# Dense projection and cross query: unmasked operands with difference weights, masked operands on GpSimd

### Which function is being tuned?

```python
vm = expert_mask(token_type_ids)[..., None]          # per position: vision (True) or language
...
ctx = ctx.transpose(0, 2, 1, 3).reshape(b, l, H)      # self-attention's result, b=16, l=100, H=512
attn_out = jnp.where(vm, ctx @ v_dense, ctx @ l_dense)
hidden_states = residual + attn_out
ci = rms_norm(hidden_states, ln_post_cross_w)
cq = heads(ci @ cq_w, NH, CHD)                        # 512 -> 256
```

### What does the change do?

In the dense products the language weights now take the unmasked context and the vision weights are replaced by vision minus language, which take the context multiplied by the vision mask. The high parts of the context are made by ScalarE and the low parts by VectorE, straight from `ctx`, with no masking. GpSimd multiplies both parts by the vision mask into one buffer `xv`. VectorE makes the weight differences. The query's operands are made straight from the hidden state. The weights have eight SBUF buffers and come in the order language, query, vision; the squares have four buffers; dense and query operands take three sets in turn; the products have eight PSUM banks, where they had six. The order of operations on ScalarE and VectorE is written out anew; TensorE's turns stay.

```diff
-        tmp = bank[0:2]
+        SLOTS = 8
...
-        x = many(2, "x", [P, 2, 2, KT, G], F32R)
-        c = sbuf(st, "c", [P, 2, KT, G], F32R)
-        sq, rstd, scaled = many(2, "sq", [P, G]), many(2, "rstd", [P, G]), many(2, "scaled", [P, G])
+        x = many(3, "x", [P, 2, KT, G], F32R)
+        xv = sbuf(st, "xv", [P, 2, KT, G], F32R)
+        sq, rstd, scaled = many(KT, "sq", [P, G]), many(2, "rstd", [P, G]), many(2, "scaled", [P, G])
...
-        place = {u: (2 + n % 6, n // 6 + 1) for n, u in enumerate(uses)}
+        place = {u: (n % 8, n // 8 + 1) for n, u in enumerate(uses)}
+        language, vision, queries = (0, 2, 4, 6), (1, 3, 5, 7), (8, 9)
+        loads = [language[0], language[1], language[2], language[3], queries[0], queries[1], *vision]
...
             def _(pe):
                         with pe.If(has_v[g] != 0):
-                            pe.wait_ge(w_low, 2 * n + 2)
-                            products(acc, 2 * n + 1, ("dense", g, 1), False, True, n == 0).then_inc(ready[b], 1)
+                            pe.wait_ge(w_low, split[vision[n]])
+                            for kt in range(KT):
+                                if n == 0:
+                                    pe.wait_ge(masked, 2 * (KT * g + kt + 1))
+                                ins = product(acc, vision[n], kt, xv[:, 0, kt, :], xv[:, 1, kt, :], False, kt == KT - 1)
+                            ins.then_inc(ready[b], 1)
...
             def _(act):
+                def context_high(g):
+                    free_set("dense", g)
                     for kt in range(KT):
+                        act.activation(by_position(operand("dense", g, 0, kt)), context(g, kt), ACT.Copy).then_inc(high_u, 1)
+
+                def query_high(g):
+                    free_set("cq", g)
+                    for kt in range(KT):
                         b, m = place["dense", g, kt]
                         act.wait_ge(taken[b], m)
...
+                        act.activation(sq[kt][:, :], hidden(g, kt), ACT.Square).then_inc(squared, 1)
+                    for kt in range(KT):
+                        act.activation(operand("cq", g, 0, kt), hidden(g, kt), ACT.Copy, scale=wcol[:, W_CROSS + kt:W_CROSS + kt + 1]).then_inc(high_c, 1)
...
+                split_high(language[0])
+                context_high(0)
+                for j in loads[1:4]:
                     split_high(j)
+                context_high(1)
+                for j in loads[4:]:
+                    split_high(j)
+                query_high(0)
+                context_high(2)
+                query_high(1)
+                rms(0)
+                store_high(0)
+                context_high(3)
+                query_high(2)
+                rms(1)
+                store_high(1)
...
+            @block.gpsimd
+            def _(pool):
                 for g in range(NG):
                     if g:
+                        pool.wait_ge(*done("dense", g - 1))
+                        pool.wait_ge(masked, 2 * KT * g)
+                    for kt in range(KT):
+                        pool.wait_ge(low_u, KT * g + kt + 1)
+                        for part in range(2):
+                            pool.tensor_tensor(xv[:, part, kt, :], operand("dense", g, part, kt).bitcast(F32), is_v[:, g * G:g * G + G],
+                                               ALU.mult).then_inc(masked, 1)
...
             def _(dve):
+                def set_apart(n):
...
+                    dve.tensor_tensor(raw[s][:, :], raw[s][:, :], raw[l][:, :], ALU.subtract).then_inc(w_apart, 1)
+
+                def context_low(g):
+                    for kt in range(KT):
+                        dve.wait_ge(high_u, KT * g + kt + 1)
+                        hi = operand("dense", g, 0, kt)
+                        dve.tensor_tensor(by_position(operand("dense", g, 1, kt)), context(g, kt), by_position(hi).bitcast(F32),
+                                          ALU.subtract).then_inc(low_u, 1)
...
+                def query_low(g):
                     for kt in range(KT):
-                        round_low(("cq", g, 0, kt))
+                        dve.wait_ge(high_c, KT * g + kt + 1)
+                        hi = operand("cq", g, 0, kt)
+                        dve.scalar_tensor_tensor(out=operand("cq", g, 1, kt), in0=hidden(g, kt), scalar=wcol[:, W_CROSS + kt:W_CROSS + kt + 1],
+                                                 in1=hi.bitcast(F32), op0=ALU.mult, op1=ALU.subtract).then_inc(low_c, 1)
...
+                split_low(language[0])
+                context_low(0)
+                for j in loads[1:4]:
                     split_low(j)
+                context_low(1)
+                for j in loads[4:6]:
+                    split_low(j)
+                for n in range(KT):
+                    set_apart(n)
+                for j in loads[6:]:
+                    split_low(j)
+                add_residual(0)
+                query_low(0)
+                context_low(2)
+                add_residual(1)
+                query_low(1)
+                invert(0)
+                open_query(0)
+                context_low(3)
+                add_residual(2)
+                query_low(2)
+                invert(1)
+                open_query(1)
...
```

More of the change, by code:

```diff
@@ L124, in build @@
                     end_stage()
-                dense_chain(nc, sem, sbuf, d, big, q_rows, q_parts, hT, is_v, is_l, con, wcol, flag, ps, ones)
+                dense_chain(nc, sem, sbuf, d, big, q_rows, q_parts, hT, is_v, con, wcol, flag, ps, ones)
                 end_stage()
@@ L1586, in mlp_chain, with dense_chain @@
     return g_parts
-def dense_chain(nc, sem, sbuf, d, big, ctx, q_parts, hT, is_v, is_l, con, wcol, flag, ps, ones):
+def dense_chain(nc, sem, sbuf, d, big, ctx, q_parts, hT, is_v, con, wcol, flag, ps, ones):
     RB = KT * P
     SCALE = 1.0 / float(np.sqrt(CHD))
+    SLOTS = 8
     bank = [ps[:, i, 0:G] for i in range(8)]
-    tmp = bank[0:2]
     with ExitStack() as st:
@@ L1595, in many @@
             return [sbuf(st, f"{name}{i}", shape, dt) for i in range(n)]
-        raw = many(2, "raw", [P, RB])
+        raw = many(SLOTS, "raw", [P, RB])
         whi = [big[:, 1, j * RB:(j + 1) * RB] for j in range(10)]
         wlo = [big[:, 1, (10 + j) * RB:(11 + j) * RB] for j in range(7)] + [big[:, 0, 4 * N + j * RB:4 * N + (j + 1) * RB] for j in range(3)]
-        x = many(2, "x", [P, 2, 2, KT, G], F32R)
-        c = sbuf(st, "c", [P, 2, KT, G], F32R)
-        sq, rstd, scaled = many(2, "sq", [P, G]), many(2, "rstd", [P, G]), many(2, "scaled", [P, G])
+        x = many(3, "x", [P, 2, KT, G], F32R)
+        xv = sbuf(st, "xv", [P, 2, KT, G], F32R)
+        sq, rstd, scaled = many(KT, "sq", [P, G]), many(2, "rstd", [P, G]), many(2, "scaled", [P, G])
         turns = [("dense", 0), ("dense", 1), ("cq", 0), ("dense", 2), ("cq", 1), ("dense", 3), ("cq", 2), ("cq", 3)]
+        order = {turn: n for n, turn in enumerate(turns)}
         uses = []
@@ L1609, in dense_chain @@
             uses += [(k, g, n) for n in range(KT if k == "dense" else 2)]
-        place = {u: (2 + n % 6, n // 6 + 1) for n, u in enumerate(uses)}
[L1612 to L1619, removed]
+        place = {u: (n % 8, n // 8 + 1) for n, u in enumerate(uses)}
+        language, vision, queries = (0, 2, 4, 6), (1, 3, 5, 7), (8, 9)
+        loads = [language[0], language[1], language[2], language[3], queries[0], queries[1], *vision]
+        slot = {j: (n, 1) for n, j in enumerate(loads[:SLOTS])}
+        slot.update({vision[2]: (slot[queries[0]][0], 2), vision[3]: (slot[queries[1]][0], 2)})
+        split = {j: n + 1 for n, j in enumerate(loads)}
+        w_high, w_low, w_apart, high_u, low_u, masked, high_c, low_c, squared, summed, inverse, q_high, q_low = (
+            sem(n) for n in ("w_high", "w_low", "w_apart", "high_u", "low_u", "masked", "high_c", "low_c", "squared", "summed", "inverse",
+                             "q_high", "q_low"))
+        w_loaded = [sem("w_loaded") for _ in range(SLOTS)]
         ready, taken = [sem("ready") for _ in range(8)], [sem("taken") for _ in range(8)]
-        def made_count(q):
-            n = sum(r[0] == q[0] for r in pieces[:number[q] + 1])
-            return (made if q[0] == "dense" else made_a), n
         def done(k, g):
@@ L1629, in done, with operand, context @@
             return ready[b], m
-        def operand(q, part):
-            k, g, e, kt = q
-            return x[g % 2][:, e, part, kt, :] if k == "dense" else c[:, part, kt, :]
+        def operand(k, g, part, kt):
+            return x[order[k, g] % 3][:, part, kt, :]
         def by_position(ap):
             return ap.rearrange("p (s b) -> p s b", b=B)
+        def context(g, kt):
+            return ctx[:, kt, :, g * GP:g * GP + GP].rearrange("p b s -> p s b")
         def hidden(g, kt):
@@ L1648, in batch_major, with before_set @@
             return ap.rearrange("p (s b) -> p b s", b=B)
+        def before_set(k, g):
+            t = order[k, g] - 3
```

(164 more changed lines are left out.)

6 lines of the change are left out of this document (removed).

### Where does the old version spend its time?

How to read it: one execution, slowest core, us unless ns; L and a number is a source line. 1 busy time by engine, 2 the same in 40 slices (tenths; PEclk the granted TensorE clock), 3 DMA queues, 4 the chain that set the end, 5 groups by cost and what they waited for, 6 DMA issues and landing times. The chain is left out here.

```text
span 1503.1 us, 24550 instructions
## 1 busy us (share of the span) xinstructions
PE 1247.6 (83%) x8848; PEld 1157.4 (77%) x8848; DVE 878.3 (58%) x1279; ACT 639.9 (43%) x1403; POOL 410.9 (27%) x507
## 2 busy tenths in 40 slices
PE   4898979996757479999988568998999999665895
PEld 2888979996647368878776458997999999654895
DVE  7898646666664626666655576678533243254665
ACT  4332137774432335556544344443333232332762
POOL 0321234440000333333310244455223331231011
PEclk9899989997778659999998789999999999789898
DMA  4222200001000597876750213323322221343101
GB/s 162 71 85 71 72 6 0 0 0 43 28 1 0 140 199 193 191 210 172 198 151 11 73 43 113 123 87 101 99 72 84 64 78 43 100 128 105 55 23 66
DMA packets 68887, 129.95 MB, mean 86 GB/s; under 512 B 22840, under 2 KB 41372, under 8 KB 67244
## 3 DMA queue, kind: packets, MB, share of 16 engines
q1 hardware_dynamic: 66668, 122.50, 29.6%
q10 hardware_dynamic: 2112, 5.95, 1.3%
HBM read 100.80 MB, written 27.62 MB: 85 GB/s over the span
## 5 line engine op out<-in xcount | busy, mean ns | idle before, releaser
L1243 PE MATMUL ps<-x,whi 128*128 128x400 f32 x944 | 253.5, 348 | 18.1 <-DVE wlo L1475 9.8
L1243 PEld LDWEIGHTS ps<-x,whi 128*128 128x128 f32 x944 | 177.3, 191 | 19.9 <-DVE wlo L1475 10.4
L1038 DVE TENSOR_REDUCE neg_max<-ps 100x2 f32<-100x722 f32 x128 | 116.3, 908 | 130.2 <-PE ps L911 130.1
L1475 DVE TENSOR_TENSOR wlo<-raw,whi 128x1024 fp32r<-128x1024 f32 (+3 forms) x66 | 83.6, 1268 | 169.2 <-ACT whi L1331 169.2
L270 PE MATMUL ps<-big 128*128 128x400 f32 x720 | 149.4, 366 | 31.5 <-DVE big L432 23.6
L270 PEld LDWEIGHTS ps<-big 128*128 128x128 f32 x720 | 136.2, 199 | 37.1 <-issue 22.7
L1243 PE MATMUL ps<-x,wlo 128*128 128x400 f32 x472 | 163.7, 347 | 0.0
L1243 PE MATMUL ps<-big,whi 128*128 128x400 f32 x504 | 139.6, 353 | 20.6 <-POOL big L1427 17.2
L1331 ACT ACTIVATE whi<-raw 128x1024 fp32r<-128x1024 f32 (+3 forms) x82 | 74.3, 907 | 150.1 <-PE ps L1243 117.3
L1243 PEld LDWEIGHTS ps<-big,whi 128*128 128x128 f32 x504 | 95.0, 192 | 24.4 <-issue 17.6
L639 ACT ACTIVATE probs<-ps,neg_max 100x100 f32<-100x100 f32 x256 | 84.3, 345 | 23.5 <-DVE neg_max L652 22.5
(11 more groups left out here) (227 smaller groups left out, 2898.6 us busy)
## 6 DMA issues: line engine op xcount, KB each, us to landing
raw<-in_w_gu SPq DMA_DIRECT2D x44, 512.0 KB, 3.6
big<-cross_k SPq DMA_DIRECT2D x16, 1086.0 KB, 7.8
raw<-in_w_qkv SPq DMA_DIRECT2D x48, 256.0 KB, 2.6
cross_k<-k_hi SPq DMA_DIRECT2D x32, 362.0 KB, 6.3
raw<-in_w_down SPq DMA_DIRECT2D x16, 384.0 KB, 3.1
mem<-in_ctx_rows ACTq DMA_DIRECT2D x16, 363.0 KB
ctx_raw<-in_ctx_t SPq DMA_DIRECT2D x16, 362.0 KB, 4.6
cross_k<-k_lo SPq DMA_DIRECT2D x16, 362.0 KB, 6.1
```

The costliest lines, as they stand in the source:

```text
L1038: dve.tensor_reduce(neg_max[m % 2][:, 2 * pp:2 * pp + 2], sc[0:S, :, 0:M], AX_X, ALU.max, negate=True).then_inc(maxed, 1)
L1243: ins = pe.matmul(acc, w[j % 3][:, c:c + P], v[:, kt, cols], start=start and kt == kts[0] and n == 0, stop=stop and kt == kts[-1] and n == ...
L1475: dve.tensor_tensor(wlo[j % 3][:, 0:R], raw[j % 2][:, 0:R], whi[j % 3][:, 0:R].bitcast(F32), ALU.subtract).then_inc(w_low_v, 1)
```

### What were the times without the change?

| | |
|---|---|
| median of 3 runs | 1495.29 us (1495.19 to 1499.52) |
| the profiled execution | 1504.85 us, span 1503.1 us |
| mean granted TensorE clock | 0.911 |
| busy share of the span: PE, PEld, DVE, ACT, POOL | 83%, 77%, 58%, 43%, 27% |
| the stage of the change | 356.4 to 502.7 us of the span |

### What did the forecast say?

The prediction took TensorE to bound the dense and query stage: 86 us of work plus 5, 11 and 3 us gave 105 instead of 146, 41 us less. It expected 1455 us for the kernel, between 1444 and 1471.

### What happened to the run time?

The edit saved 3.1% of the run time.

The changed kernel takes 1450.18 us (median of 4 runs, 1447.61 to 1457.05) against 1496.66 us (median of 4) for the kernel before: ratio 0.9694, 95% interval 0.9657 to 0.9732, 46.5 us less by the medians. The profiled execution took 1447.61 us, span 1445.8 us, granted clock 0.927.

The account below looks back on a forecast made before the run.

Parts of the forecast that it names:

- TensorE's own work, 86 us: Dense and query stage: 336 products 67 us, sums of squares 15 us, small closing products an estimated 4 us.
- 5 until the first product: Start of the dense and query stage: an estimated 5 us before TensorE's first product.
- 11 for low clock and waits: Dense and query stage: an estimated 11 us of TensorE's low clock and leftover waits.
- 15 us: TensorE's sums of squares in the stage: 15 us, taken from the profile of the kernel before.
- VectorE would lose 29 us of work: VectorE in the stage: roughly 46 - 14 = 32 us less work, reduced by 3 us for weight differences.
- 900 ns: Price of each rounded copy on ScalarE and each subtraction with one permuted input, four of each per group.
- the way to the other side: GpSimd products and VectorE subtractions slow each other in on-chip memory; stage 147 us, kernel about 1496; slower overall: chance 0.02.
- the forecast's 59: VectorE's remaining work in the stage after the change: 59 us, where it was busy 87.9 us.
- sixteen operations of preparation: VectorE's queue: a group's residual waits behind eight masked copies and eight subtractions for a later group, some 11.5 us.
- lose their two-buffer handshake: Query operands: the change was said to remove their two-buffer handshake; no size was given.
- the last group's masks would have slack: GpSimd masking: only the last group waits for it, with slack; no size was given.
- the step from fewer masked copies to no waits: Taking masked copies off VectorE would make TensorE the limit, with leftover waits inside an 11 us term.

### Why was the prediction right, and where its reasons failed?

The time was right: forecast 1455 us (1444 to 1471), measured 1450.18. 41 us less were forecast and 46.5 came by the medians; in the profiled executions the stage alone gave 49.8.

**The main cause.** TensorE had been idle for more than a third of the 146.3 us stage because three links made VectorE and TensorE take turns: with two square buffers a group's query operands could not be finished until TensorE had done the next group's dense product; the residual that frees a PSUM bank stood behind the preparation of a later group; and half of that preparation made vision operands that three of four groups never use with these inputs. Loosening these three in the kernel before, with nothing else of the change, took the stage from 146.3 to 104.9 us and the kernel to 1452.57 us, ratio 0.9681 against 0.9694 for the whole change. GpSimd's masking and the difference weights are not needed for that.

A wait cost more than its own length here. TensorE's idle time in the stage fell by 38.0 us with the change (52.2 to 14.3), and its busy time by 11.8 us for the same 392 instructions (94.06 to 82.23), at a mean granted clock of 0.89 where it was 0.79. In the kernel before, the products behind the 13.9 us wait ran at a granted clock of 0.50 (423.4 to 427.6 us):

```profile
423.43 4.37 PE L1678 MATMUL ps<-c,big 128*128 128x400 f32 x12 [13.86 <-DVE hT L1819]
```

At 1.00, 24 query products took 4.81 us near the end of the same stage (494.6 us), 2.4 for twelve.

**Right: after the change TensorE is the limit.** The forecast built the new stage from TensorE's own work, 86 us, plus 5 until the first product, 11 for low clock and waits, and 3 behind the last: 105 us. The stage took 96.5 us: TensorE was busy 82.2 us, the first product came after 5.2 us, the last one ended 4.5 us before the stage did, and the gaps between came to 4.5 us. The busy time holds the low clock. The first three dense outputs of the changed kernel:

```profile
363.61 4.97 PE L1679 MATMUL ps<-x,big 128*128 128x400 f32 x12 [6.63 <-DVE x L1830]
...
368.66 4.02 PE L1679 MATMUL ps<-x,big 128*128 128x400 f32 x12
...
372.66 2.44 PE L1679 MATMUL ps<-x,big 128*128 128x400 f32 x12
```

From 363.6 to 372.4 us the granted clock was 0.50 to 0.53, nearly all at the lower of the two levels (1.2 GHz of 2.4), from 372.6 to 387.2 it was 1.00. From start to start these outputs took 5.05, 4.00 and 2.42 us, and the first group's sums of squares, again at 0.50, took 4.88 where the next group's took 2.47. That makes an estimated 6.6 us of low clock, and with the gaps 11 us: this term came as forecast. The term that was too large is TensorE's own work, 86 us against an estimated 76 (82.2 less 6.6). Half of that lies in the sums of squares: the forecast took 15 us over from the kernel before, where a group's eight instructions were split by waits or, in the last group, met a granted clock of 0.67; unbroken and at 1.00 they take 2.47 us a group, 9.9 for four.

**Wrong: VectorE would lose 29 us of work.** It lost 10.3 (87.9 to 77.6). The forecast priced the subtractions at 900 ns; they took 1232 on average, and the weight splits 1336 where they had taken 690, because GpSimd read SBUF at the same time. This is the mechanism that the forecast named as the way to the other side, with a doubling, and a doubling it was while GpSimd worked; but its price was 9.0 us of the stage and not the whole gain. With masks for the last group alone the stage took 87.5 us and VectorE 63.9, close to the forecast's 59. Where it hurt: VectorE ended the first residual at 391.0 us, TensorE stood 3.0 us before the first sums of squares, and those then ran at a lower granted clock, 5.67 us in place of 2.93. The changed kernel's timeline of TensorE, the sums of group 0 and of group 1:

```profile
390.25 5.67 PE L1707 MATMUL ps<-sq,con 128*128 128x400 f32 x8 [3.00 <-ACT sq L1755]
...
409.78 2.93 PE L1707 MATMUL ps<-sq,con 128*128 128x400 f32 x8
```

After that stand the granted clock was 0.50 from 390.2 to 395.1 us, the lower of its two levels; from 400.0 to 417.1 us it was 1.00. The Trainium skill's page "SBUF — State Buffer", section "Who interferes with whom", says that a VectorE instruction with two SBUF inputs contends with a GpSimd instruction that reads SBUF, and one with at most one SBUF input outside the two-port modes does not. The traces agree on both: four splits with two SBUF inputs took 5.51 us beside GpSimd and 2.49 without, and four residuals with one input in PSUM took 2.00 beside it (the second group's, at 398.9 us) and 2.01 without.

**Incomplete: why TensorE waited.** The forecast said that the residual queues behind sixteen operations of preparation. That link is real: with the residual put ahead of them and nothing else the stage fell by 16.0 us, and with the unused vision operands left out by 17.7. But it priced neither of two further links. The square buffers appeared at most in "lose their two-buffer handshake", which can as well mean the two rounding buffers: with two square buffers in place of four the changed kernel lost 20.1 us in the stage (1473.02 us). The six-bank rotation, in which a query product sits in a bank that the next group's dense product still holds, was not mentioned; eight banks alone gave 15.1 us in the kernel before. The single gains add to more than the whole, as they cut the same chain at different links. So the time came right partly by luck: the step from fewer masked copies to no waits does not hold by itself. With those copies gone but two square buffers the kernel took 1473.02 us, above the forecast's 1471, and with the copies still on VectorE but the three links loosened the stage lost 41.4 of the 49.8 us. Buffers that the forecast left without a price carried 20 us of it.

**Nearly right: the last group's masks would have slack.** TensorE waited 1.5 us for them, and not at all once GpSimd masked that group alone.

**Left open.** The first 47.0 us fell to 28.9; leaving out the unused vision operands alone brought 35.0. The other 6 us go with the order of the weights and their eight buffers, or with the single copy per operand; that was not isolated. Four square buffers as the only edit to the kernel before were not tried.

### What carries over to other kernels?

When two engines take turns, ask of each wait which buffer or bank it waits for and what stands ahead of the releaser in its engine's queue; two more buffers of 400 columns were worth 20 us in the changed kernel. A floor built from the engine that will be the limit gave the time well here, even though the account of the other engine was wrong by 19 us; it holds only if the waits do go, so each of them needs its own reason. Work moved to GpSimd was not free for VectorE: masks for the three groups that never use them cost it 13.6 us of busy time.

### What did the runs show of the hardware?

A VectorE subtraction of 128x512 with both inputs in SBUF took 0.69 us alone and 1.38 us (5.51 / 4) while GpSimd multiplied two SBUF operands, and GpSimd's products took 1.35 us each in that stretch (eight in 10.80) against 0.95 us for the shortest, which ran beside VectorE's residuals. The rows of both engines in the changed kernel:

```profile
377.71 10.80 POOL L1804 TENSOR_TENSOR xv<-x,is_v 128x400 fp32r<-128x400 f32 x8 [2.83 <-PE ps L1700]
```

```profile
378.16 5.47 DVE L1824 TENSOR_TENSOR raw<-raw,raw 128x512 f32<-128x512 f32 x4
383.55 5.51 DVE L1816 TENSOR_TENSOR big<-raw,big 128x512 fp32r<-128x512 f32 x4
```

The two engines advanced by one instruction each per 1.36 us or so. The Trainium skill's page "SBUF — State Buffer", section "SBUF: two separate sides", says that the one that starts first holds the port pair that the two engines share for its whole instruction. Taken strictly, a round would be an estimated 0.62 + 0.95 = 1.57 us, with four splits in 2.49 us alone and GpSimd's shortest product; the measured 1.36 us is shorter, so some part of each instruction ran beside the other's. The profile's times of GpSimd's instructions are rough, and what part it was is not shown.
